# A graph layer in pairs of groups: one-hot rows two pairs ahead, selections at the end of VectorE's step, picks in two PSUM banks

## The diff under test

One-hot rows are made for pair p + 2 instead of p + 1, and behind the low parts in VectorE's step; the selection comes behind them. A picked row belongs to a group one pair later. TensorE waits for the one-hot rows at the start of a step and not ahead of a pick's last product, and for the selection ahead of the transposes of the picked group. The picks alternate between `ps_early` and `ps_nodes` as long as their selection is ahead of step 158 (`2 * NORM_ITER`); later ones use `ps_early`. A pick waits for the last selection that read its own bank. The number of picks stays.

```diff
-FIRST_PICK, LAST_PICK = SPLIT_X + PIECES // 4 + 1, 2 * ITERS - 3
-SPLIT_X1 = LAST_PICK
+FIRST_PICK, LAST_PICK = SPLIT_X + PIECES // 4 + 1, 2 * ITERS - 4
+SPLIT_X1 = LAST_PICK + 1
...
-            picks.append((2 * (end + 2) + 1, begin - 1, end + 1))
+            picks.append((2 * (end + 3) + 1, begin - 1, end + 1))
...
+BANK0 = [q % 2 if select < 2 * NORM_ITER else 0 for q, (_, _, select) in enumerate(PLAN0)]
+BANK0_AGAIN = {q: max(k for k in range(q) if BANK0[k] == BANK0[q]) for q in range(len(PLAN0)) if BANK0[q] in BANK0[:q]}
...
+        ps_picked0 = [(ps_early, ps_nodes[:, 0:CB * D])[bank] for bank in BANK0]
...
                 pe.wait_ge(S0["rows"][g % RING], landed(S0, g))
+                if g in PICK0_OF:
+                    pe.wait_ge(S0["picked"], 2 * PICK0_OF[g] + 2)
...
-                    if not PRODUCTS0.get(p - 1):
-                        wait_for(pe, S0["onehot"], pair(p)[-1])
+                    wait_for(pe, S0["onehot"], pair(p)[-1])
...
-                products = PRODUCTS0.get(p, ())
-                pick_rows(S0, products[:-1], [ps_early])
-                if products:
-                    wait_for(pe, S0["onehot"], pair(p + 1)[-1])
-                pick_rows(S0, products[-1:], [ps_early])
+                pick_rows(S0, PRODUCTS0.get(p, ()), ps_picked0)
...
                     if c == 0:
-                        if S is S0 and q > 0:
-                            pe.wait_ge(S["picked"], 2 * q - 1)
+                        if S is S0 and q in BANK0_AGAIN:
+                            pe.wait_ge(S["picked"], 2 * BANK0_AGAIN[q] + 1)
...
-                for q, (_, _, select) in enumerate(PLAN0):
-                    if select == p:
-                        select_rows(S0, PLAN0, q, [ps_early])
...
-                for g in pair(p + 1):
-                    onehots(g, edge[:, g % RING, :, 0:WIN], iota_sb[:, :]).then_inc(S0["onehot"], 1)
...
                 offset_messages(p - 2)
+                for g in pair(p + 2):
+                    onehots(g, edge[:, g % RING, :, 0:WIN], iota_sb[:, :]).then_inc(S0["onehot"], 1)
+                for q, (_, _, select) in enumerate(PLAN0):
+                    if select == p:
+                        select_rows(S0, PLAN0, q, ps_picked0)
...
-                for g in pair(0):
+                for g in (*pair(0), *pair(1)):
```

## What the kernel has to compute

```python
# layer 0
tmp = jnp.concatenate([x[dst], x[src], edge_attr_32], axis=1)   # 48 + 48 + 32 = 128
h = jax.nn.relu(tmp @ W1 + b1)                                  # hidden 128
msg = h @ W2 + b2                                               # 48
out = jax.ops.segment_sum(msg, dst, num_segments=N_NODES)
x = _layernorm(x + out)
# layer 1
m = jax.nn.relu(x[src] + edge_attr_48)
x = _layernorm(x + ((1.0 + eps[0]) * x + jax.ops.segment_sum(m, dst, num_segments=N_NODES)))
```

## Where the time went without the edit

| | |
|---|---|
| median of 3 runs | 4044.94 us (4034.4 to 4055.5) |
| the profiled execution | 4045.21 us, span 4043.3 us |
| TensorE matmuls busy | 3595.4 us (89%) |
| VectorE busy | 2267.2 us (56%) |
| ScalarE busy | 842.3 us (21%) |
| GpSimd busy | 2569.4 us (64%) |
| mean granted TensorE clock | 0.904 of full speed |
| TensorE busy, 170 to 1690 us | 1378.11 us, clock 0.91 |
| TensorE busy, 1690 to 2060 us | 348.11 us, clock 0.92 |

### Its profile

One profiled execution on the slowest core, in us unless ns is written; L12 is line 12 of the kernel. 1 busy time (PEld: TensorE's weight loads), 2 busy tenths in 40 slices (PEclk: granted clock), 3 DMA queues, 4 the chain that ended last, 5 costly groups with the idle time before them and its releaser, 6 DMA issues.

```text
span 4043.3 us, 50874 instructions
## 1 busy us (share of the span) xinstructions
PE 3595.4 (89%) x18202; PEld 2968.8 (73%) x18202; DVE 2267.2 (56%) x4705; ACT 842.3 (21%) x2057; POOL 2569.4 (64%) x2692
## 2 busy tenths in 40 slices
PE   4799898998988998999998888989888988889998
PEld 3577776777777777777877777777777777777787
DVE  3343443444444444444445777777777777777776
ACT  2233333333232333333331000000000000001111
POOL 5666666666666666666664666666666666666664
PEclk7698989899999988999997999999999999999888
DMA  5222222222222222222221222222222222222222
GB/s 106 34 35 37 35 35 37 35 36 36 36 37 37 35 37 35 35 37 39 41 41 36 50 47 51 49 50 49 48 50 50 50 47 50 50 49 49 53 53 44
DMA packets 408228, 178.26 MB, mean 44 GB/s; under 512 B 279196, under 2 KB 407138, under 8 KB 407874
## 3 DMA queue, kind: packets, MB, share of 16 engines
q0 software_dynamic: 86016, 66.23, 12.9%
q1 hardware_dynamic: 319778, 108.26, 11.7%
q10 hardware_dynamic: 2178, 0.48, 0.1%
HBM read 169.74 MB, written 5.00 MB: 43 GB/s over the span
## 4 chain that ended last, share of the span: by engine, by line
PE 37%; DVE 23%; another core or an unknown queue 20%; issue 15%; ACT 4%; POOL 1%; DVEq 1%; DMA 0%; SPq 0%
PE ps_early L882 8%; DVE at_place L1104 6%; PE ps_h L882 6%; DVE picked L1111 6%; PE ps_t L882 5%; PE ps_out L789 5%; PE ps_h L840 5%; PE ps_as L781 3%; PE ps_t L807 2%; DVE msg L1039 2%; DVE acc L1030 2%; DVE edgeT L1135 2%; DVE hot L1016 1%; POOL edge L561 1%
## 5 line engine op out<-in xcount | busy, mean ns | idle before, releaser
L561 POOL DMA_INDIRECT edge<-x,resid_sb x1430 | 1366.3, 955 | 759.6 <-issue 373.6
L561 POOL DMA_INDIRECT edge<-x_dram,resid_sb x1258 | 1202.9, 956 | 691.1 <-issue 356.0
L1104 DVE TENSOR_TENSOR at_place<-place_row,ps_out 125x1280 fp32r<-125x1280 f32 x440 | 651.4, 1481 | 257.0 <-ACT msg L686 188.5
L882 PE MATMUL ps_h<-x_parts,at_place 125*128 125x480 f32 x3080 | 775.6, 407 | 20.0 <-issue 14.7
L882 PE MATMUL ps_early<-x_parts,at_place 125*128 125x480 f32 x2680 | 729.6, 421 | 65.4 <-DVE edge L1016 52.3
L882 PE MATMUL ps_t<-x_parts,at_place 125*128 125x480 f32 x3040 | 757.2, 403 | 19.9 <-issue 19.2
L882 PEld LDWEIGHTS ps_h<-x_parts,at_place 125*128 125x128 f32 x3080 | 623.5, 205 | 131.4 <-issue 27.3
L882 PEld LDWEIGHTS ps_early<-x_parts,at_place 125*128 125x128 f32 x2680 | 519.3, 195 | 261.8 <-issue 125.7
L882 PEld LDWEIGHTS ps_t<-x_parts,at_place 125*128 125x128 f32 x3040 | 599.9, 201 | 125.7 <-issue 33.6
L781 PE MATMUL ps_as<-hot,msg 128*97 128x48 f32 x3128 | 368.0, 252 | 227.8 <-issue 105.9
L781 PEld LDWEIGHTS ps_as<-hot,msg 128*97 128x97 f32 x3128 | 350.1, 177 | 269.4 <-issue 117.8
(11 more groups left out here) (77 smaller groups left out, 2166.0 us busy)
## 6 DMA issues: line engine op xcount, KB each, us to landing
edgeT<-e SPq DMA_DIRECT2D x196, 192.0 KB
place_row<-rows_dram SPq DMA_DIRECT2D x440, 62.5 KB
edge<-e SPq DMA_DIRECT2D x196, 128.0 KB
edge<-x,resid_sb POOLq DMA_INDIRECT x1430
edge<-x_dram,resid_sb POOLq DMA_INDIRECT x1258
x_win<-xT SPq DMA_DIRECT2D x391, 9.0 KB
acc<-xT SPq DMA_DIRECT2D x10, 234.4 KB
feats<-x SPq DMA_DIRECT2D x10, 234.4 KB
```

The costliest lines, as they stand in the source:

```text
L561: pool.indirect_dma_start(out=cols, out_offset=None, in_=rows_of, in_offset=bass.IndirectOffsetOnAxis(ap=index, axis=0)).then_inc(done, 16)
L882: last = nc.tensor.matmul(banks[q % len(banks)], lhsT=at_place[:, q % PLACED, c, :], rhs=x1_parts[:, c, part, :], start=(c == 0 and part = ...
L1104: nc.vector.tensor_tensor(at_place[:, q % PLACED, :, :], place_row[:, q % PLACED, :].unsqueeze(1).to_broadcast([NP, CHUNKS, P]), ps_places ...
```

## Expected

The prediction took TensorE to set layer 0's pace while picks run (busy 1378 of 1520 us). It summed 4045 - 55 + 117 + 35 to about 4140 us, range 4050 to 4220.

## Timing with the edit

Run time went up by 1.9%.

The changed kernel takes 4123.07 us (median of 8 runs, 4114.35 to 4128.77) against 4045.59 us for the kernel before on the same chip: ratio 1.0186, 95% interval 1.0168 to 1.0205, so 77 us slower. The experiments ran on two other chips, where the kernel before takes 4084.29 us (the first four) and 4088.48 us (the two with fewer products and fewer gathers); between chips only ratios are compared.

What follows compares the result with a forecast made beforehand.

Steps and rivals of the forecast that it cites:

- The bank that is read last in the step: Layer 0 from step 158: 26 picks wait 4.5 us each for the previous pick's selection, last in VectorE's step; 117 us lost.
- the way to the other side: Late layer 0: ScalarE and VectorE answer at once, stalls about 1 us (26 us), clock regained; about 4005 us; faster 0.14.
- The clock term: Late layer 0: slow TensorE clock behind the stalls for the bank costs 1 to 2 us each, 35 us in all.
- The 55 us for the one-hot waits: Layer 0: TensorE's 45.1 us of waits before picks' last products go, plus a few microseconds later; gain 55 us.

Runs made afterwards that it cites:

- the first four: Changed kernel with late selections first: 0.9997; with all layer 0 picks in one bank: 4423.36 us; gathers one pair further ahead, late selections first: 0.9998, kernel before: 1.0003.

## Looking back

### Why the total came out near the forecast and the way there did not

- **The bank that is read last in the step: right in kind, too large in size.** The prediction said that the picks from step 158 on, which all share one bank, would wait for a selection that now stands at the end of VectorE's step. That is the main cause of the 77 us: with only those selections put back at the start of the step, the kernel took 4084.23 us on a chip where the kernel before takes 4084.29 (ratio 0.9997, interval 0.9986 to 1.0007), against 1.0186 with them last. Forcing all picks of layer 0 into one bank took the kernel to 4423 us on that chip, in one run.
- **Its size.** Forecast were 26 waits of 4.5 us, 117 us, and 35 us for a slower clock behind them, 152 us. The trace has 27 waits (the pick of step 156 waits too), 94.0 us in all or 3.5 us each, and layer 0 grew by 76 us in those steps, as some 21 us of other waits went. The term was sized from a step of the kernel before in which ScalarE's rounding, at 1788.15, came 3.5 us behind the end of the output layer:

```profile
1782.69 1.96 PE L789 MATMUL ps_out<-w_sb,hT 128*128 128x48 f32 x16
```

In the new kernel an answer as late as that was there in one wait of each four steps, 5.6 to 8.9 us. In the steps right behind such a wait the rounding came at once (0.04 us behind the end of the output layer, 1815.09 to 1815.13), and the waits shrank to 2.41 us with a step's `at_place` and 1.02 us without. So the way to the other side that the prediction named, an answer at once and stalls of about 1 us, held for 17 of the 27 waits. The clock term measured next to nothing: over the same steps TensorE's rows were busy for 413.1 us before and 416.5 us after, at 0.90 and 0.89 of full speed, some 3 us instead of 35.

- **The 55 us for the one-hot waits: this step failed.** The wait for the next pair's one-hot rows ahead of a pick's last product, 45.1 us up to 1690 us, did go, and the new kernel was only 1.2 us ahead after 156 steps. The prediction took an idle time of the busiest engine (1378 of 1520 us) for time that can be won. But up to there a little less waiting or work on TensorE does not shorten layer 0, and fewer gathers on GpSimd do. Taking one of the gathers of each pair away (7.25 to 6.25) took 242 us off, 1.33 us a pair; taking a fifth of TensorE's pick products away, 133 us of matmuls, took off 8 us. With the one-hot wait gone, TensorE waited at the transposes (54.1 us instead of 16.5) and at the sums (67.9 instead of 57.4), and ran at a slightly lower clock (0.90 instead of 0.91).
- **The sum.** 4140 us forecast, 4123 us measured: the gain was put 54 us too high and the loss 76 us too high, and the two errors mostly cancelled. The total is no evidence for its terms.
- **What stays open.** Why a gather less gives that much time back is not shown. GpSimd does not run freely: by the program, its second gather of a pair waits for TensorE's output layer. In the kernel before, that gather starts 0.14 us behind ScalarE's rounding (1788.15), which needs the same output layer:

```profile
1788.29 0.94 POOL L561 DMA_INDIRECT edge<-x,resid_sb  x1 [1.84 <-remote]
```

From 600 to 1500 us, 80 of 83 pairs have such a wait with the late selections put first (142.6 us), and 85 of 95 pairs with a gather less in each (144.5 us). In the trace's record of semaphores every one ends when the output layer's semaphore rises, a median of 4.1 and 3.7 us behind the end that TensorE's row shows, so that mostly no releaser is named. Gathers and TensorE thus wait for each other in turn; this wait is 1.7 us a pair on the mean, and 1.5 us with a gather less. Letting the gathers run a pair further ahead took nothing off (ratio 0.9998 with the late selections put first, 1.0003 on the kernel before), and GpSimd still waited for the output layer in 77 of 83 pairs. Whether the issue of a gather counts, its transfer, or what it does to TensorE (whose clock rose to 0.95 with fewer gathers) was not separated.

The Trainium skill, in "Perfetto Trace Analysis", section "Identifying the Most-Contended Engine", says that matmul busy time is no good measure of how close TensorE is to its peak, and that occupancy tells the most-contended engine and is a fair measure for GpSimd. In keeping with the first, TensorE's rows in the new kernel were 92% busy (277.23 of 300 us), and 7% fewer matmuls a pair gave 0.2%. The second did not help here: GpSimd was only 65% busy (193.76 of 300 us), and a gather less in each pair gave 5.9%; the 0.30 us behind each gather and the wait in each pair do not count as busy.

### What to carry to other kernels

When a buffer's reader moves to the end of a step, look for every user of that buffer, and for the stretch in which the second buffer is not to be had: two banks hid the move for 156 steps, and 27 picks with one bank lost all of 76 us. Before an idle time of a busy engine is counted as gain, take a little work from one engine after the other and see which gives time back; here that was GpSimd at 65% busy, and not TensorE at 92%. And a chain that answers late in one step may answer at once in the steps behind a long wait: here ten waits of 27 had the late answer in them and made 65 of the 94 us, so size a new wait from the delay once and from the durations in the chain for those that follow.

### What the runs showed that was not expected

In dense stretches the other engines see TensorE's results some microseconds behind the ends that its rows show, and behind a long wait of TensorE almost at once. In GpSimd's waits for the output layer, from 600 to 1500 us, the median was 4.1 us with the late selections put first, and 0.33 us with all picks in one bank, where TensorE stands still in every few steps. Two places in the new kernel: first a step that follows a dense one, then the step behind a wait of 8.93 us.

```profile
1789.86 1.96 PE L792 MATMUL ps_out<-w_sb,hT 128*128 128x48 f32 x16
...
1798.38 0.55 ACT L689 ACTIVATE msg<-ps_out 128x192 fp32r<-128x192 f32 x2 [8.52 <-remote]
```

```profile
1812.42 0.87 PE L784 MATMUL ps_as<-hot,msg 128*97 128x48 f32 x8
...
1813.33 0.61 DVE L1057 COPY w_edge<-ps_as 48x128 f32<-48x128 f32 x2 [10.15 <-PE ps_as L784]
```

In the first, ScalarE starts 6.56 us after the end shown (1791.82); in the second, VectorE starts 0.04 us after it. The Trainium skill, in "Perfetto Trace Analysis", section "Tensor Engine Instruction (MATMUL, LD_WEIGHTS)", says that the end of such a row is an estimate and that the semaphore is raised only once PSUM has acknowledged all bytes. A release behind the row's end, 6.56 us here, agrees with that in kind. I had read this as TensorE's array working off a queue, so that its own work would set the pace; with a fifth of the products left out the kernel took 0.9978 of the time and not 0.967, so its own work does not set the pace, and why the release is late stays open.
